# Row masks for padded queries, late normalization of cross attention and a new block order of the first experts in a two-layer decoder

### What is the reference?

```python
x = x + attn0(ln(x))              # 16 heads of 64, causal with slopes, 2 null keys
x = x + xattn0(ln(x), ctx)        # 8 heads of 16
x = x + ffn0(ln(x))               # 160 experts, top 8, silu, inner 64
x = x + attn1(ln(x))              # 16 heads of 8, causal
x = x + xattn1(ctx, ctx, ln(x))   # 16 heads of 8, mask
x = x + ffn1(ln(x))               # 8 experts, top 2, swiglu

# a cross attention
logits = einsum('bhqd,bhkd->bhqk', q, k) * scale      # + causal, or mask
attn = softmax(logits, axis=-1)
out = einsum('bhqk,bhkd->bhqd', attn, v) @ Wo.T + bo
# ffn0
top_w, top_idx = top_k(sigmoid(x @ router_w.T + bias), 8)      # normed, * 2.5
h1w = silu(einsum('th,eih->eti', x, w_gate)) * combine.T[:, :, None]
routed = einsum('eti,ehi->th', h1w, w_down)
```

### What was edited?

- **Row masks.** Queries of the second attention are made by one DVE operation (`qs`), and POOL multiplies them by a mask of 32 own rows for each of four heads; the eight memsets fall away. The selection of a core's own tiles is a product with a scaled identity (`pick_rows`) in place of DVE operations, and POOL selects the residual within the loop. Three heads ahead in place of two, four probability buffers in place of three.
- **Constants** of the second attention are made by DVE during blocks 4 to 9 of the first experts.
- **Cross attentions.** Probabilities are transposed unnormalized; reciprocals are spread by 8 small products a unit, copied by ACT and multiplied into the output by DVE. Tiles are transposed, copied and projected two at a time. The dense weights' remainders are 2 ahead of the layer norm and 6 behind the bias.
- **First experts.** Lead 12 in place of 16; steps 36 to 39 and 60 to 63 have no gate product; the last block's down product is not split; the routing is finished for the first of four chunks, then for the rest; the first weights are fetched and split before the layer norm; operands come in two halves.
- **Warm-up products** (8, 8, 10) without use of their result ahead of the first transposes.

```diff
+def keep_warm(k, pe, bank, times):
+    for _ in range(times):
+        pe.matmul(k.bank(bank), k.ident_bf[:], k.select0[:].rearrange("p j c -> p (j c)")[:, 0:S], start=True, stop=True)
...
 # cross_attention, gpsimd
-                if on_pool is not None:
-                    on_pool(pool)
-                for u in range(U):
-                    pool.wait_ge(s["inverted"], u + 1)
-                    pool.tensor_tensor(pr[u][:], pr[u][:], rs[u][:].unsqueeze(2).to_broadcast([P, HALF, KC]),
-                                       ALU.mult).then_inc(s["normed"], 1)
+                if late_pool is not None:
+                    late_pool(pool)
 # vector
+                def output(u):
+                    v.wait_ge(s["shared"], u + 1)
+                    v.wait_ge(s["pv"], u + 1)
+                    if u >= 2:
+                        v.wait_ge(s["y_done"], u - 1)
+                    v.tensor_tensor(oT[u % 2][:].rearrange("p g q -> p (g q)"), ps[:, O[u % 2], 0:2 * P], share[u][:],
+                                    ALU.mult).then_inc(s["o_evac"], 1)
 # tensor
+                def spread(u):
+                    pe.wait_ge(s["inverted"], u + 1)
+                    if u == 0:
+                        pe.wait_ge(s["scored"], U)
+                    for j in range(HALF):
+                        last = pe.matmul(shares(u)[32 * (j % 4):32 * (j % 4) + 32, (j // 4) * P:(j // 4 + 1) * P],
+                                         rs[u][:, j:j + 1].to_broadcast([P, 32]), k.ident[:], start=True, stop=True)
+                    last.then_inc(s["spread"], 1)
...
 # stage_cross_attention_1
+    EARLY = 2
+    def early_pool(pool):
+        for e in range(EARLY):
+            k.dense.make_low(pool, e)
+    def late_pool(pool):
+        for e in range(EARLY, NE1):
+            k.dense.make_low(pool, e)
...
 # stage_experts_0
-    LEAD, LAG, EARLY = 16, 6, 3
-    LATE = 5
+    LEAD, LAG, EARLY = 12, 6, 2
+    LATE = 4
+    DOWNS_ONLY = (9, 15)
...
-                sp.wait_ge(k.x_done, tiles_added(LN_EXPERTS0))
+                sp.wait_ge(k.x_done, tiles_added(LN_CROSS0))
...
+                pool.memset(parts[:], 0.0).then_inc(s["parts_zero"], 1)
                 layernorm_pool(k, pool, LN_EXPERTS0)
                 k.recycle_semaphores(earlier)
-                pool.memset(parts[:], 0.0).then_inc(s["parts_zero"], 1)
+                pool.wait_ge(k.z_ready, tiles_to(LN_EXPERTS0))
                 weights_low(0)
+                weights_low(1)
...
+                def output_direct(w):
+                    pe.matmul(k.bank(YB), down(raw, w), hid[u % (R // 2)][:, w % 2, :], start=False, stop=(w == PAIRS - 1),
+                              skip_group_check=True).then_inc(s["y_units" if w < PAIRS - 1 else "y_all"], 1)
...
 # stage_attention_1
-    AHEAD = 2
-    RPROB = 3
+    AHEAD = 3
+    RPROB = 4
...
-                for r in range(2):
+                def pad_queries(g):
+                    pool.wait_ge(s["q_made"], g + 1)
                     for j in range(4):
-                        pool.memset(qz[r][j][:].bitcast(F32), 0.0).then_inc(s["q_zero"], 1)
+                        pool.tensor_scalar(qz[g % 2][:, j, :], qs[:].bitcast(F32), own_rows[:, j:j + 1], 0.0, ALU.mult,
+                                           ALU.add).then_inc(s["q_padded"], 1)
+                pool.wait_ge(k.z_ready, tiles_to(LN_ATTENTION1))
                 pool.memset(vpad[:].rearrange("p t h e -> p (t h e)"), 0.0).then_inc(s["vpad_zero"], 1)
+                pad_queries(0)
...
-                def prepare_q(g, j):
-                    r, rows = g % 2, slice(32 * j, 32 * j + 32)
...
-                    last = v.scalar_tensor_tensor(qz[r][j][rows, :], qhi[rows, :].bitcast(F32), sel[0][rows, 0:1],
-                                                  ps[rows, TB, 0:SQ], ALU.mult, ALU.add)
+                def prepare_q(g):
...
+                    v.scalar_tensor_tensor(qs[:], qhi[:].bitcast(F32), sel[0][:, 0:1], ps[:, TB, 0:SQ], ALU.mult,
+                                           ALU.add).then_inc(s["q_made"], 1)
...
-                pe.wait_ge(s["zq_picked"], 1)
-                for t in range(NQ):
-                    last = pe.transpose(ps[:, TB, t * P:(t + 1) * P], k.zq[:, t, :], k.ident[:])
+                for i, (even, odd) in enumerate((FIRST, SECOND)):
+                    for n, t in enumerate((even, odd)):
+                        last = pe.matmul(ps[:, TB, i * P:(i + 1) * P], k.z[:, t, :], pick_rows[:, i, n, :], start=(n == 0), stop=(n == 1))
```

More of the change, by code:

```diff
@@ L162, in count @@
         pool.iota(self.key[:], [[1, S]], base=0, channel_multiplier=0, allow_small_or_imprecise_dtypes=True).then_inc(self.counted, 1)
[L164 to L175, removed]
+        pool.memset(self.own_rows[:], 1.0).then_inc(self.counted, 1)
@@ L182, in make @@
                 v.tensor_scalar(dst[:, :, c, :], src, scale, None, ALU.mult)
-        v.wait_ge(self.selected, 2)
-        for n in range(2):
-            v.tensor_scalar(self.sel[n][:], self.sel_i[n][:], -1.0, None, ALU.mult)
+        else:
+            v.wait_ge(self.selected, 2)
+            for n in range(2):
+                v.tensor_scalar(self.sel[n][:], self.sel_i[n][:], -1.0, None, ALU.mult)
+            v.wait_ge(self.picked, NQ)
+            for i in range(NQ):
+                for n in range(2):
+                    v.tensor_scalar(self.pick_rows[:, i, n, :], k.ident[:], self.pick[:, i, n:n + 1], None, ALU.mult)
 class DenseWeights:
@@ L1057, in cross_attention @@
         sm, rs = ([sb(f"{n}{u}", [P, HALF]) for u in range(U)] for n in ("sm", "rs"))
-        pT = [sb(f"pT{r}", [KC, HALF, P]) for r in range(2)]
+        pT = [sb(f"pT{u}", [KC, HALF, P]) for u in range(U)]
+        share = [sb(f"share{u}", [P, 2 * P]) for u in range(U)]
         oT = [sb(f"oT{r}", [P, 2, P]) for r in range(2)]
@@ L1124, in invert, with residual @@
                     v.reciprocal(rs[u][:], sm[u][:]).then_inc(s["inverted"], 1)
-                soften(0)
[L1127 to L1134, removed]
+                def output(u):
[5 more added lines that the diff above has]
+                                    ALU.mult).then_inc(s["o_evac"], 1)
+                def residual(t):
+                    v.wait_ge(s["y_done"], (t + 1) * U1)
+                    if t == 0:
+                        v.wait_ge(s["bo_added"], 1)
+                    add_tile(k, v, n + 1, x, t, ps[:, Y[t % 2], 0:P])
+                soften(0)
+                soften(1)
+                invert(0)
+                soften(2)
+                invert(1)
+                soften(3)
+                invert(2)
+                invert(3)
+                output(0)
+                output(1)
+                output(2)
+                residual(0)
+                output(3)
+                for t in range(1, tiles):
+                    residual(t)
+                variance(k, v, n + 1)
             @block.scalar
@@ L1157, in evacuate, with share_out @@
                     act.wait_ge(s["ptr"], u + 1)
[L1158 to L1167, removed]
+                    act.activation(pT[u][:].rearrange("p h q -> p (h q)"), two_banks(u), ACT.Copy).then_inc(s["pt_evac"], 1)
+                for two in range(tiles // 2):
+                    normed_out(two)
+                for two in range(tiles // 2):
+                    query_out(two)
                 if on_scalar is not None:
                     on_scalar(act, 1)
[L1170 to L1178, removed]
+                def share_out(u):
+                    act.wait_ge(s["spread"], u + 1)
+                    act.activation(share[u][:], shares(u), ACT.Copy).then_inc(s["shared"], 1)
+                exps(0)
+                exps(1)
                 evacuate(0)
+                evacuate(1)
+                exps(2)
+                evacuate(2)
                 exps(3)
[L1181 to L1184, removed]
+                share_out(0)
+                share_out(1)
+                evacuate(3)
+                share_out(2)
+                share_out(3)
             @block.tensor
             def _(pe):
-                pe.wait_ge(k.x_done, tiles_added(n))
                 pe.wait_ge(k.preloaded, k.all_preloaded)
@@ L1251, in project @@
                     pe.wait_ge(s["o_evac"], u + 1)
+                    if half == 0 and i < 2:
+                        pe.wait_ge(s["shared"], 3 + i)
                     if half == 0 and i >= 2:
@@ L1295, in stage_cross_attention_0, with early_pool @@
     k.constants1 = constants = Attention1Constants(k)
-    def on_pool(pool):
+    def early_pool(pool):
         constants.count(pool)
         block_diagonal(k, k.cross[1], pool)
-    cross_attention(k, k.cross[0], LN_CROSS0, k.x, NT, HDC0 ** -0.5, True, on_pool, lambda v: constants.make(k, v))
+    cross_attention(k, k.cross[0], LN_CROSS0, k.x, NT, HDC0 ** -0.5, True, early_pool)
 def stage_cross_attention_1(k):
     k.dense.high_out = k.sem("f1_wh_out")
-    last = NE1 - 1
-    def on_pool(pool):
-        for e in range(last):
+    EARLY = 2
```

(106 more changed lines are left out.)

367 lines of the change are left out of this document (212 added, 155 removed).

### Where does the old version spend its time?

One profiled execution on the slowest core, in us unless ns is written; L12 is line 12 of the kernel. 1 busy time (PEld: TensorE's weight loads), 2 busy tenths in 40 slices (PEclk: granted clock), 3 DMA queues, 4 the chain that ended last, 5 costly groups with the idle time before them and its releaser, 6 DMA issues.

```text
span 443.5 us, 6401 instructions; the slowest of 8 cores (436.1 to 443.5 us)
## 1 busy us (share of the span) xinstructions
PE 353.1 (80%) x2115; PEld 253.0 (57%) x2115; DVE 294.0 (66%) x685; ACT 274.0 (62%) x544; POOL 250.7 (57%) x293
## 2 busy tenths in 40 slices
PE   0398688999879577797999999998728677577896
PEld 0277575666546345574677777775415455345785
DVE  6667867777632396666655556659487886464796
ACT  3377577777732153589788888876215788345572
POOL 3588467667540432245877787769742445394063
PEclk9998969999989798599999999999956999989699
DMA  7430000000000001143332233110060000000000
GB/s 167 90 76 2 1 0 1 2 0 2 1 1 1 1 0 57 39 122 92 96 96 65 79 95 97 47 47 25 0 254 31 1 1 2 0 0 1 2 2 13
DMA packets 28578, 17.86 MB, mean 40 GB/s; under 512 B 3640, under 2 KB 27648, under 8 KB 28544
## 3 DMA queue, kind: packets, MB, share of 16 engines
q1 hardware_dynamic: 28544, 17.44, 14.0%
HBM read 17.30 MB, written 0.13 MB: 39 GB/s over the span
## 4 chain that ended last, share of the span: by engine, by line
PE 52%; DVE 18%; POOL 13%; issue 8%; ACT 6%; DMA 1%; POOLq 0%; DVEq 0%; ACTq 0%
PE ps L278 10%; PE ps L280 9%; PE ps L279 9%; PE ps L966 4%; PE ps L939 4%; DVE ln_out L345 4%; POOL f_hl L1441 3%; PE ps L949 3%; POOL f_wl L1436 3%; POOL a_prob L1704 2%; POOL f_wl L217 2%; PE ps L903 2%; DVE f_val L2116 2%; PE ps L1877 1%; POOL ln_rstd L352 1%
## 5 line engine op out<-in xcount | busy, mean ns | idle before, releaser
L1436 POOL TENSOR_TENSOR f_wl<-f_raw,f_wh 128x1024 fp32r<-128x1024 f32 (+1 forms) x25 | 53.5, 2141 | 17.2 <-ACT f_wh L1525 17.2
L1441 POOL TENSOR_TENSOR f_hl<-f_hid,f_hh 128x1024 fp32r<-128x1024 f32 x20 | 49.1, 2453 | 21.6 <-ACT f_hh L1532 21.5
L1557 ACT ACTIVATE f_act_h<-ps 128x512 f32<-128x512 f32 x80 | 47.2, 607 | 18.9 <-PE ps L280 18.6
L1572 DVE TENSOR_TENSOR f_hid<-f_act_h,ps 128x1024 f32<-128x1024 f32 x40 | 47.0, 1216 | 11.2 <-PE ps L1470 11.2
L547 POOL TENSOR_SCALAR a_prob<-a_prob,a_rsum 128x130 f32<-128x130 f32 (+1 forms) x64 | 33.6, 542 | 32.4 <-DVE a_rsum L809 32.4
L1576 DVE TENSOR_TENSOR f_hl<-f_hid,f_hh 128x1024 fp32r<-128x1024 f32 x20 | 29.5, 1474 | 32.6 <-ACT f_hh L1532 32.6
L278 PE MATMUL ps<-f_xh,f_wh 128*128 128x512 f32 (+1 forms) x112 | 44.4, 396 | 3.0 <-POOL f_wl L1436 2.6
L1532 ACT ACTIVATE f_hh<-f_hid 128x1024 fp32r<-128x1024 f32 x40 | 42.7, 1067 | 5.5 <-DVE f_hid L1572 5.3
L279 PE MATMUL ps<-f_xh,f_wl 128*128 128x512 f32 (+1 forms) x112 | 41.8, 374 | 0.0
L280 PE MATMUL ps<-f_xl,f_wh 128*128 128x512 f32 (+1 forms) x112 | 41.6, 371 | 0.0
L662 ACT ACTIVATE a_prob<-a_prob,a_nmax 128x130 f32<-128x130 f32 (+3 forms) x64 | 35.4, 555 | 7.9 <-DVE a_nmax L797 7.9
(11 more groups left out here) (354 smaller groups left out, 978.4 us busy)
## 6 DMA issues: line engine op xcount, KB each, us to landing
f_raw<-in_expert_gates SPq DMA_DIRECT2D x20, 256.0 KB, 3.0
f_raw<-in_expert_downs SPq DMA_DIRECT2D x20, 256.0 KB, 3.3
f_dense<-in_dense_pairs SPq DMA_DIRECT2D x4, 768.0 KB, 7.7
a_qn<-in_L_attn_w_q SPq DMA_DIRECT2D x1, 512.0 KB, 5.3
a_kn<-in_L_attn_w_kv SPq DMA_DIRECT2D x1, 512.0 KB, 8.2
a_vv<-in_L_attn_w_kv SPq DMA_DIRECT2D x1, 512.0 KB, 9.1
a_vv<-in_L_attn_w_out SPq DMA_DIRECT2D x1, 512.0 KB, 4.9
x_resid<-in_x SPq DMA_DIRECT2D x1, 256.0 KB, 3.6
```

The lines of the kernel that those rows point to most:

```text
L1436: pool.tensor_tensor(wl[n % WR][:, cols, :], raw[n % WR][:, cols, :], wh[n % WR][:, cols, :].bitcast(F32), ALU.subtract).then_inc(s["low_o ...
L1441: pool.tensor_tensor(hl[u % (R // 2)][:], hid[u % (R // 2)][:], hh[u % (R // 2)][:].bitcast(F32), ALU.subtract).then_inc(s["hl_odd"], 1)
L1557: act.activation(act_h[w % RA // 2][:, w % 2, :], k.bank(HB[w % len(HB)]), ACT.Silu).then_inc(s["act_done"], 1)
L1572: v.tensor_tensor(hid[u % (R // 2)][:], act_h[u % (RA // 2)][:], ps[:, first:first + 2, :], ALU.mult).then_inc(s["hid_done"], 1)
```

### How long did it take before?

| | before |
|---|---|
| time, median of 3 | 443.81 us (443.75 to 444.33) |
| profiled execution: time, span of the slowest core | 444.7 us, 443.5 us |
| busy PE / DVE / ACT / POOL | 353.1 / 294.0 / 274.0 / 250.7 us |
| entry of the first experts, 175 to 180 us: granted clock | 0.63 |
| first experts, 180 to 323 us: PE busy | 132.8 us of 143 |
| entry of the second attention, 323 to 338 us: granted clock | 0.54 |
| loop of the second attention, 338 to 384 us: PE / DVE / ACT / POOL busy | 33.3 / 32.2 / 32.6 / 18.4 us of 46 |
| second experts, 410 to 443 us: PE busy | 28.5 us of 33 |

### What happened to the run time?

The edit hardly moved the run time (+0.34%).

| | before | after |
|---|---|---|
| time, median | 443.82 us (6 runs, 443.65 to 444.33) | 445.41 us (6 runs, 445.03 to 445.83) |
| ratio | | 1.0034, 95% interval 1.0021 to 1.0047 |
| busy PE / DVE / ACT / POOL | 353.1 / 294.0 / 274.0 / 250.7 us | 361.4 / 296.2 / 270.6 / 248.7 us |
| granted clock, mean of the cores' span, by core | 0.927 to 0.945 | 0.940 to 0.950 |

The change made the kernel 1.6 us slower. In some executions the cores of one die run at a lower granted clock and the kernel takes longer; all times in this document are those of the other executions.

A forecast was written before the change was run, and what follows sets the result against it. The prediction took each of four stages as bounded by a different thing and summed stage by stage: 4.5 + 5 + 1.4 + 3.1 + 3.5 + 3 + 2.5 = 23 us, counted as 20 for overlaps, giving 424 us, range 415 to 433.

The forecast's parts named there:

- entry 1.4: Entry of the first experts: moving POOL's buffer clearing away speeds the normalization of four tiles from 2.69 us, gaining 1.4 us.
- clock 2.5: Entry of the first experts: split operands and warm-up matmuls raise the granted clock of 0.63, gaining 2.5 us.
- end 3: Output-only end of the first experts, POOL-paced: fewer such steps and a full-precision last block give about 3 us.
- entry 3.1: Entry of the second attention: moving POOL's buffer clearing away speeds normalization from 4.40 us, gaining 3.1 us.
- clock 1: Entry of the second attention: split operands and warm-up matmuls raise the granted clock of 0.54, gaining 1 us.
- loop 2.5: Second attention: padding moved to POOL and another head ahead shorten the 46 us loop perhaps 2 us, first scores 0.5.
- 3.2 us of constants off VectorE: First cross attention: its VectorE loses 3.2 us of constants, counted within the 4.5 us gain there.
- one more head ahead: Second attention's loop: a longer lead, with padding moved to POOL, shortens the 46 us loop by perhaps 2 us.
- Cross attentions, 4.5 and 5 us: Both cross attentions: multiply off POOL, division behind the value product, remainders moved; 4.5 us off the first, 5 the second.
- 8.58 us of weight remainders on POOL: Second cross attention: its chain stands behind this POOL work; moving it early or last was part of the 5 us gain.
- VectorE's series of 10.4 us: Cross attentions after the change: four softenings of about 1.6 us and four sums with reciprocals of 0.95 carry the chain.
- The way to the other side: Whole kernel: 9.4 us of POOL padding, spreading matmuls and copies, and shorter lead end at 446 us; slower had chance 0.03.

### Why was the prediction wrong?

The forecast was 424 us (415 to 433), faster by 20; the kernel took 445.41 us against 443.82. **The main cause is where the change put small pieces of work in the order of an engine.** In these traces each engine takes its work in the order of its program, and three times the change put something ahead of work that TensorE waits for. The costs were measured by taking each placement back with all work kept:

- With the second attention's constants made in the first cross attention again, the first experts took 6.4 us less (149.68 to 143.26).
- With POOL's selection of the residual behind the last head instead of in the middle of the loop, the second attention took 5.0 us less (64.98 to 59.94).
- With the old order of queries and keys and two heads of lead in place of three, it took 3.5 us less (64.98 to 61.49).

With these three undone, and the padding one head later in POOL's order, the kernel takes 430.56 us against 443.67 of the kernel before beside it, a ratio of 0.9733 (0.9628 to 0.9838). Gains and losses of the stages in us, from the medians of the eight cores:

| stage | forecast | changed kernel | all placements undone |
|---|---|---|---|
| first cross attention | 4.5 | 2.8 | 0.3 |
| first experts (entry 1.4, clock 2.5, end 3) | 6.9 | -0.6 | 5.8 |
| second attention (entry 3.1, clock 1, loop 2.5) | 6.6 | -5.1 | 7.0 |
| second cross attention | 5 | 0.6 | 0.6 |

So the gains that the forecast counted in the experts and the second attention are there in size once the placements are undone; their prices were not in its sum. A second and smaller cause is in the two cross attentions, where 9.5 us were forecast and 0.9 remain.

Point by point:

- **Taking 3.2 us of constants off VectorE in the first cross attention was counted as pure gain.** This is the first step that failed. Moved back there, the constants cost 2.3 us (stage 23.99 to 26.32); among the experts they cost 6.4. TensorE was busy 105.7 of 110 us there and VectorE only 72.9, so VectorE had room on average; that does not say that it may be late at a given weighting. Each part stands between two weightings, and the largest took 2.65 to 2.84 us. TensorE stands for a late weighting twice, 2.4 and 2.7 us; the granted clock then shows half speed for 3.4 us behind each gap. Over the 30 us in question TensorE was busy 24.7 us in place of 28.5. With the constants moved back, the weightings of this stretch start 5.7 us apart, pair by pair; with the parts between them, 6.2 and 7.7. Part of the length of a part is a wait that VectorE has either way: without the parts, its own remainders there take up to 3.47 us beside POOL's work, where the one ahead of the query weights took 1.23. How the 6.4 us divide between the parts' own work and that wait is not shown.
- **The entries** of the first experts and the second attention were forecast to gain 1.4 and 3.1 us by faster normalizations, and that is right: they fell from 2.69 to 1.12 and from 4.40 to 1.11 us. With 3.5 us for the clock and split operands, 8 us in all were counted; measured, the attention's first probabilities come 5.7 us earlier and the experts' first weighting 7.6 us earlier, of which 2.8 is the lead that is four steps of 0.69 us shorter and is only work put off (a step is three products of 0.23 us). How much of it the warm-up products gave was not tried by itself.
- **First experts, 3 us for the end** and 4 for the entry: with the constants out of the way the stage takes 143.26 us against 149.12 before, 5.9 less. The sum was of the right size. The shorter lead and the steps without a gate product are still in that kernel, so they are not what cost; what each of them gives was not tried by itself.
- **Second attention, 2.5 us gained in the loop:** it lost 10.8 instead (the stage got 5.1 longer though its first probabilities came 5.7 earlier). The prediction moved the padding from VectorE to POOL, named its 9.4 us of POOL's time as a risk, and counted nothing for where it stands; it is 7.4 us (four groups of 1.85). POOL's busy time is not what costs: with the residual behind the last head, cutting most of the padding of two groups moved the stage by 0.1 us more. What costs is where POOL stands in its queue: it waits 2.2 us for queries and then works, while probabilities that are ready lie behind. In the same way TensorE stands 2.84 us at the product of the keys with transposes behind it that could have run, because ScalarE does the exponentials of three heads, now six operations, before it copies the queries. The forecast took "one more head ahead" as slack; it lengthened the queue before each group. The clock made it worse: in the loop it was 0.82 in place of 0.96. The padding's place was measured only together with the others: from the kernel with the late residual alone to the one with everything undone the stage falls by 7.1 us more (59.94 to 52.81). Of this 3.5 is the order as measured alone. If the effects add up, which was not tried, the other 3.6 are the padding's place and the clock; TensorE's two gaps of 3.99 us in front of padded groups are 1.40 and 1.21 us there.
- **Cross attentions, 4.5 and 5 us:** measured 2.8 and 0.6. Of the 2.8, 2.3 are the constants alone, so the new order of the cross attention itself gave about 0.5 us in each. For the second, the step that failed is the reading that it stood behind 8.58 us of weight remainders on POOL. (The forecast's own working, VectorE's series of 10.4 us with 6 us ahead of it and 6 behind, makes 22.4 us; that fits the 4.5, but would take 2.5 off the second's 24.9 us, not 5.) The chain of waits shows one release at each step, but beside the remainders VectorE's own series of maxima, subtractions and sums was as long: the last of its four reciprocals came 17.6 us after the root before and 16.7 us after it now. The first comes 2.4 us earlier, but the last exponential stands behind a copy on ScalarE, so only 0.9 us reach the end, and the longer chain behind it (spread, copy, multiply) takes 7.6 us in place of 7.3. The last reciprocal of the kernel before, then the lines of VectorE and ScalarE in the kernel after:

```profile
401.99 0.20 DVE L1124 RECIPROCAL x_rs<-x_sm 128x8 f32<-128x8 f32 x1
```

```profile
399.24 0.80 DVE L1171 TENSOR_REDUCE x_sm<-x_pr 128x8 f32<-128x616 f32 x1
400.40 1.02 ACT L1229 ACTIVATE x_pT<-ps 77x1024 f32<-77x1024 f32 x1 [1.19 <-PE ps L1300]
401.32 0.70 ACT L1225 ACTIVATE x_pr<-x_sc 128x616 f32<-128x616 f32 x1
402.06 0.79 DVE L1171 TENSOR_REDUCE x_sm<-x_pr 128x8 f32<-128x616 f32 x1 [1.78 <-ACT x_pr L1225]
402.89 0.20 DVE L1172 RECIPROCAL x_rs<-x_sm 128x8 f32<-128x8 f32 x1
```

- **The way to the other side** was named as padding, spreading and a shorter lead adding up to 446 us. The size was near the result, but by luck: with all three kept and the placements undone, the kernel takes 430.56 us. It was the place of the work that cost, not its amount.

### What carries over to other kernels?

An engine with room on average may have none at a given place: before work is moved into another queue, read what stands behind it there and when that is due, and put it behind whatever TensorE waits for next. Work that waits for a late producer (the queries) belongs as late in a queue as its consumer allows; here one head later was enough, together with the old order of the loop. When a large change moves the time little, cut the trace at the same instruction of every stage and compare lengths and milestones: it showed at once which stages had gained and then lost.

### What did the runs show of the hardware?

- VectorE's small operations with both ends in SBUF can be stretched by a POOL operation beside them. Of the four 128x128 operations that copy the query weights for the second attention, one took 2429 ns and the others 216 to 220. It began at 231.72 us and ended at 234.15; POOL's remainder ran from 231.62 to 234.07. Of the next four, for the keys, one took 2422 ns and ended at 241.69, 0.08 us behind POOL's remainder again. In the cross attention of the kernel before all four took 216 or 217 ns. The Trainium skill, "SBUF — State Buffer", section "SBUF: two separate sides", says that VectorE, in a mode that uses two ports, and GpSimd take a shared pair of ports as an exclusive lock for a whole instruction, and that the other one blocks. The trace agrees in the time: 216 became 2429 ns beside an instruction of 2.45 us. Which mode the operation ran in, the trace does not show.
- The entries look the same: the four normalizations of the second attention took 4.40 us beside POOL's memsets and 1.11 us with no POOL work beside them.
- Short idle gaps of TensorE in an otherwise full stretch came with half clock here: 3.4 us behind the gaps of 2.4 and 2.7 us in the experts, and 10.1 us at 0.50 that began inside the 2.84 us at the keys. Gaps of 1.40 and 1.21 us in the loop of the kernel with everything undone had none. The gap costs more than its own length: taking away what caused the two in the experts, 5.1 us together, shortened the stage by 6.4.
